# A four-layer graph block on eight cores: new instruction orders around GpSimd's root steps, and two block sums moved to constant diagonals

## The edit

The lists of calls of GpSimd, ScalarE, VectorE and TensorE are written anew; the steps in them are the same ones, but for the sum of b's blocks 2 and 3. There GpSimd forms Z * x3, and TensorE adds 3 * x3, Z * x3 and -(Z - 1) * n in a bank of pair a by products with three constant diagonals (3, 1 and -1), from which VectorE takes the statistics and the output. GpSimd makes the two new diagonals. The diff, cut to its core; the rest of it is order alone, and p is the pair, g the graph.

```diff
@@ -117,6 +117,8 @@
         bias_parts = sb("bias_parts", [P, SUMMED_ROWS, P], F32R)
         ident = sb("ident", [P, P])
         self_diag = sb("self_diag", [P, P])
+        three_diag = sb("three_diag", [P, P])
+        minus_diag = sb("minus_diag", [P, P])
         part_rows = sb("part_rows", [P, P], F32R)
         first_row = sb("first_row", [P, P], BF16)
         bn_var = sb("bn_var", [P, 2])
@@ -223,6 +225,15 @@
 
 
         STEPS = [(a, 0, 2), (a, 2, 4), (b, 0, 2), (b, 2, 3), (b, 3, 4)]
+
+        SUMMED = [(b, 2, 3), (b, 3, 4)]
+
+        def summed(p, lo, hi):
+            return SUMMED.index((p, lo, hi)) + 1
+
+        def sum_of(p, k):
+
+            return (a, b)[1 - p.k].bank[:, k, 0:P]
 
         def step(p, lo, hi):
             return STEPS.index((p, lo, hi)) + 1
@@ -330,6 +341,18 @@
                                             ALU.add)
                 op.then_inc(sem("adj_diag"), 1)
 
+            def sum_parameters():
+
+                pool.wait_ge(sem("ident"), 1)
+                pool.tensor_scalar(three_diag[:, :], ident[:, :], 3.0, None, ALU.mult)
+                pool.tensor_scalar(minus_diag[:, :], ident[:, :], -1.0, None, ALU.mult).then_inc(sem("sum_diags"), 1)
+
+            def old_product(p, lo, hi):
+
+                pool.wait_ge(sem("gates"), step(p, lo, hi))
+                pool.tensor_tensor(p.x_share[:, lo:hi, :], p.gates[:, lo:hi, P:2 * P], p.x3[:, lo:hi, :], ALU.mult)\
+                    .then_inc(sem("old_product"), 1)
+
             def conv_parameters():
 
                 def columns(first, count):
@@ -399,51 +422,54 @@
                 pool.tensor_tensor(first, first, second, ALU.mult).then_inc(sem("features"), 1)
 
 
+            ones(a)
             constants()
-            ones(a)
-            ones(b)
             bias_rows()
             zero_edges(a)
+            zero_edges(b)
             layer_parameters()
             add_self(a, 0)
+            add_self(a, 1)
+            ones(b)
             rsqrt(0, a, 0)
+            add_self(b, 0)
             rsqrt(0, a, 1)
-            add_self(a, 1)
-            add_self(b, 0)
+            add_self(b, 1)
             rsqrt(0, b, 0)
             rsqrt(0, b, 1)
-            add_self(b, 1)
+            sum_taps(0, 4)
             rsqrt(1, a, 0)
-            sum_taps(0, 4)
             rsqrt(1, a, 1)
-            conv_parameters()
             sum_taps(4, 8)
             low_weights(0)
             rsqrt(1, b, 0)
+            rsqrt(1, b, 1)
             low_weights(1)
+            conv_parameters()
             low_weights(2)
-            rsqrt(1, b, 1)
             low_weights(3)
+            low_weights(4)
+            low_weights(5)
             rsqrt(2, a, 0)
             rsqrt(2, a, 1)
-            low_weights(4)
-            low_weights(5)
+            sum_parameters()
             low_weights(6)
+            rsqrt(2, b, 0)
             low_weights(7)
+            rsqrt(2, b, 1)
+            low_weights(8)
+            low_weights(9)
             multiply_factors(a, "right")
-            low_weights(8)
-            zero_edges(b)
-            low_weights(9)
-            rsqrt(2, b, 0)
-            rsqrt(2, b, 1)
             multiply_factors(a, "left")
+            multiply_factors(b, "right")
             low_weights(10)
             low_weights(11)
+            multiply_factors(b, "left")
             low_weights(12)
-            multiply_factors(b, "right")
-            multiply_factors(b, "left")
             rsqrt3(a, 0, 2)
             rsqrt3(a, 2, 4)
+            old_product(b, 2, 3)
+            old_product(b, 3, 4)
             rsqrt3(b, 0, 2)
             rsqrt3(b, 2, 3)
             rsqrt3(b, 3, 4)
...
@@ -607,82 +633,82 @@
             hidden(a, 1)
             norm0(b)
             copy_u1(b, 0)
+            copy_u1(b, 1)
             high_weights(0)
-            copy_u1(b, 1)
             hidden(b, 0)
+            hidden(b, 1)
             norm1(a)
             copy_x2t(a, 0)
             copy_x2t(a, 1)
             copy_q(a, 0)
-            hidden(b, 1)
-            copy_q(a, 1)
             high_weights(1)
             high_weights(2)
+            copy_q(a, 1)
+            norm1(b)
+            copy_x2t(b, 0)
             high_weights(3)
             negate_max(a, 0)
+            copy_x2t(b, 1)
+            copy_q(b, 0)
+            negate_max(a, 1)
             exponentials(a, 0)
+            copy_q(b, 1)
             exponentials(a, 1)
-            negate_max(a, 1)
             exponentials(a, 2)
             exponentials(a, 3)
             copy_expo_t(a, 0)
+            high_weights(4)
+            negate_max(b, 0)
             copy_expo_t(a, 1)
-            high_weights(4)
-            norm1(b)
-            copy_x2t(b, 0)
+            exponentials(b, 0)
+            negate_max(b, 1)
             high_weights(5)
-            copy_x2t(b, 1)
-            copy_q(b, 0)
+            exponentials(b, 1)
+            exponentials(b, 2)
+            exponentials(b, 3)
+            copy_expo_t(b, 0)
             high_weights(6)
+            copy_expo_t(b, 1)
+            norm2(a)
+            high_x3(a)
             high_weights(7)
-            copy_q(b, 1)
+            copy_x3t(a)
+            hidden_conv(a)
             high_weights(8)
-            negate_max(b, 0)
-            norm2(a)
-            exponentials(b, 0)
-            high_x3(a)
-            exponentials(b, 1)
-            negate_max(b, 1)
-            exponentials(b, 2)
-            copy_expo_t(b, 0)
-            hidden_conv(a)
-            exponentials(b, 3)
+            high_weights(9)
+            norm2(b)
             features(a, "right0")
+            high_x3(b)
+            relu_msg(a)
             features(a, "right1")
-            high_weights(9)
-            copy_expo_t(b, 1)
-            copy_x3t(a)
+            copy_x3t(b)
+            features(a, "left0")
+            hidden_conv(b)
             high_features(a, "right")
+            features(a, "left1")
+            high_features(a, "left")
...
@@ -933,12 +959,18 @@
                 dve.tensor_tensor(p.y3[:, lo:hi, :], p.x_share[:, lo:hi, :], p.y3[:, lo:hi, :], ALU.subtract)\
                     .then_inc(sem("y3"), 1)
 
+            def y3_rows(p, lo, hi, i):
+                return sum_of(p, i) if (p, lo, hi) in SUMMED else p.y3[:, i, :]
+
             def statistics3(p, lo, hi):
 
                 count = step(p, lo, hi)
-                dve.wait_ge(sem("y3"), count)
+                if (p, lo, hi) in SUMMED:
+                    dve.wait_ge(sem("y3_sum"), summed(p, lo, hi))
+                else:
+                    dve.wait_ge(sem("y3"), count)
                 for i in range(lo, hi):
-                    op = dve.bn_stats(p.bn6[:, 3, i, :], p.y3[:, i, :])
+                    op = dve.bn_stats(p.bn6[:, 3, i, :], y3_rows(p, lo, hi, i))
                 op.then_inc(sem("bn6_3"), 1)
                 dve.wait_ge(sem("bn6_3"), count)
                 for i in range(lo, hi):
@@ -951,7 +983,7 @@
             def norm3(p, lo, hi):
                 dve.wait_ge(sem("rstd3"), step(p, lo, hi))
                 for i in range(lo, hi):
-                    dve.tensor_scalar(p.out[:, i, :], p.y3[:, i, :], p.stats[:, 3, i, 0:1], p.rstd[:, 3, i:i + 1],
+                    dve.tensor_scalar(p.out[:, i, :], y3_rows(p, lo, hi, i), p.stats[:, 3, i, 0:1], p.rstd[:, 3, i:i + 1],
                                       ALU.subtract, ALU.mult).then_inc(sem("out_rows"), 1)
 
 
@@ -966,108 +998,104 @@
             statistics0(a, 1)
             scaled_part(b, 0)
             residual0(b, 0)
+            statistics0(b, 0)
             scaled_part(b, 1)
-            statistics0(b, 0)
             residual0(b, 1)
             statistics0(b, 1)
             norm0(b)
             residual1(a, 0)
+            statistics1(a, 0)
             negative_mask(a)
-            statistics1(a, 0)
+            mask_adjacency(a)
             residual1(a, 1)
             statistics1(a, 1)
             norm1(a)
-            mask_adjacency(a)
-            mask_adjacency(b)
             residual1(b, 0)
             statistics1(b, 0)
-            weigh_scores(a, 0)
-            weigh_scores(a, 1)
             residual1(b, 1)
             statistics1(b, 1)
             norm1(b)
             negative_mask(b)
+            weigh_scores(a, 0)
+            weigh_scores(a, 1)
+            mask_adjacency(b)
+            weigh_scores(b, 0)
             invert_sums(a)
+            weigh_scores(b, 1)
             residual2(a, 0)
             statistics2(a, 0)
             residual2(a, 1)
             statistics2(a, 1)
-            weigh_scores(b, 0)
             norm2(a)
-            weigh_scores(b, 1)
+            invert_sums(b)
+            residual2(b, 0)
+            statistics2(b, 0)
+            residual2(b, 1)
             low_x3(a)
+            statistics2(b, 1)
             high_odd(a)
             low_odd(a)
+            norm2(b)
+            next_even_less_odd(a)
             even_less_odd(a)
-            invert_sums(b)
```

(238 more changed lines are left out.)

4 lines of the change are left out of this document (removed).

## The program it belongs to

```python
x = layernorm(x + prelu(adj @ (x @ W) + bias))                      # layer 0
h = relu(((1 + eps) * x + adj @ x) @ W1 + b1)                       # layer 1
x = layernorm(x + h @ W2 + b2)
sim = (x @ W) @ x.T * adj                                           # layer 2
x = layernorm(x + softmax(where(mask, sim, -1e30)) @ x)
# layer 3
h = relu(bn1(conv1(x)))                                             # 1 tap
x_conv = relu(bn2(conv2(h)) + x)                                    # 17 taps over the nodes
s = x @ w_se.T + b_se
A = exp(-squared_distances(s)) * adj
x_nmp = A @ relu(x @ w_msg.T + b_msg)
gi, gh = concat(x_conv, x_nmp) @ w_ih.T + b_ih, x @ w_hh.T + b_hh
r, z = sigmoid(gi_r + gh_r), sigmoid(gi_z + gh_z)
n = tanh(gi_n + r * gh_n)
x = layernorm(x + (1 - z) * n + z * x)
```

## Where the time went without the edit

| what | value |
|---|---|
| median time of three runs | 100.41 us |
| the profiled execution's own time | 100.08 us |
| its span on the slowest core (core 5) | 98.3 us |
| spans of the eight cores | 96.0 to 98.3 us |
| busy, share of the span: TensorE | 83.9 us, 85% |
| VectorE | 63.2 us, 64% |
| GpSimd | 52.0 us, 53% |
| ScalarE | 49.5 us, 50% |
| chain that ended last: TensorE, GpSimd, ScalarE, VectorE | 58%, 18%, 11%, 6% |

### Profiler output for the unedited kernel

The page is one execution under the profiler, slowest core; times in us unless marked ns, Lnnn a source line. Parts: engine busy times, 40 slices in busy tenths (PEclk is TensorE's granted clock), DMA queues, the critical chain, the costliest instruction groups (busy, mean ns, idle before and its releaser), DMA issues.

```text
span 98.3 us, 1555 instructions; the slowest of 8 cores (96.0 to 98.3 us)
## 1 busy us (share of the span) xinstructions
PE 83.9 (85%) x522; PEld 75.0 (76%) x522; DVE 63.2 (64%) x198; ACT 49.5 (50%) x116; POOL 52.0 (53%) x93
## 2 busy tenths in 40 slices
PE   3999897999369989879998999999999999999000
PEld 3986795998247867548998989999999999998000
DVE  0641897759900777762998066678437885889990
ACT  4003448184057899699991589736504512224200
POOL 6992339889989854795398960283200000220160
PEclk9999999999966999999999999999999999999995
DMA  3589998960000000000000000000000000002003
GB/s 39 166 188 327 287 335 308 296 263 24 0 3 0 0 3 0 0 0 7 0 0 0 0 0 0 7 0 0 0 0 0 0 7 0 0 26 84 0 0 107
DMA packets 2460, 6.08 MB, mean 62 GB/s; under 512 B 274, under 2 KB 1042, under 8 KB 2324
## 3 DMA queue, kind: packets, MB, share of 16 engines
q1 hardware_dynamic: 2448, 5.98, 19.7%
q10 hardware_dynamic: 4, 0.01, 0.1%
HBM read 5.46 MB, written 0.52 MB: 61 GB/s over the span
## 4 chain that ended last, share of the span: by engine, by line
PE 58%; POOL 18%; ACT 11%; DVE 6%; issue 4%; POOLq 1%
PE bank L1262 17%; PE bank L1302 13%; PE bank L1106 5%; ACT room L496 4%; POOL rstd L372 4%; PE bank L1098 4%; POOL minus_mean L369 3%; PE bank L1177 3%; POOL adj_diag L329 3%; PE bank L1112 2%; POOL w_lo L358 2%; PE bank L1192 2%; PE bank L1084 2%; PE bank L1210 2%; PE bank L1127 1%
## 5 line engine op out<-in xcount | busy, mean ns | idle before, releaser
L1262 PE MATMUL bank<-conv_h,w_hi 128*128 128x256 f32 x52 | 15.7, 303 | 0.3 <-POOL w_lo L358 0.3
L358 POOL TENSOR_TENSOR w_lo<-w_raw,w_hi 128x384 fp32r<-128x384 f32 (+1 forms) x13 | 12.7, 998 | 5.3 <-ACT w_hi L591 5.3
L383 POOL TENSOR_TENSOR rstd<-var_eps,minus_half 128x2 f32<-128x2 f32 (+1 forms) x5 | 3.4, 672 | 22.7 <-DVE var_eps L948 22.7
L1262 PE MATMUL bank<-conv_l,w_hi 128*128 128x256 f32 x52 | 14.7, 283 | 0.0
L1262 PE MATMUL bank<-conv_h,w_lo 128*128 128x256 f32 x52 | 14.7, 283 | 0.0
L1262 PEld LDWEIGHTS bank<-conv_h,w_hi 128*128 128x128 f32 x52 | 9.8, 189 | 0.6 <-POOL w_lo L358 0.4
L1262 PEld LDWEIGHTS bank<-conv_h,w_lo 128*128 128x128 f32 x52 | 9.8, 189 | 0.1
L1262 PEld LDWEIGHTS bank<-conv_l,w_hi 128*128 128x128 f32 x52 | 9.8, 189 | 0.0
L372 POOL TENSOR_TENSOR rstd<-var_eps,minus_half 128x2 f32<-128x2 f32 x12 | 9.1, 758 | 0.5
L399 POOL TENSOR_TENSOR room<-room 96x512 f32<-96x512 f32 x4 | 5.7, 1416 | 4.6 <-ACT room L545 4.6
L797 DVE CUSTOM_DVE_ANT_0 room<-bank,weights 128x256 f32<-128x256 f32 x8 | 3.1, 422 | 6.4 <-PE bank L1192 6.3
(11 more groups left out here) (146 smaller groups left out, 246.9 us busy)
## 6 DMA issues: line engine op xcount, KB each, us to landing
x_adjt<-in_x_adj_t SPq DMA_DIRECT2D x4, 384.0 KB, 6.8
w_raw<-in_w_split SPq DMA_DIRECT2D x1, 1280.0 KB, 12.4
adj<-in_adj SPq DMA_DIRECT2D x2, 512.0 KB, 11.4
w_raw<-in_w_split SPq DMA_DIRECT2D x1, 576.0 KB, 14.6
mask<-in_mask SPq DMA_DIRECT2D x2, 256.0 KB, 11.1
out_x<-room SPq DMA_DIRECT2D x3, 128.0 KB, 1.7
w_all<-in_w_full SPq DMA_DIRECT2D x1, 320.0 KB, 8.8
out_x<-room SPq DMA_DIRECT2D x2, 64.0 KB, 1.7
```

Of the source, the lines that this page charges most:

```text
L358: pool.tensor_tensor(w_lo[:, lo * P:hi * P], w_raw[:, lo * P:hi * P], w_hi[:, lo * P:hi * P].bitcast(F32), ALU.subtract).then_inc(sem("w_p ...
L1262: op = pe.matmul(out.rearrange("p (g n) -> p g n", g=2), block_of(wp, w), part[which][:, :, k:k + half], start=(at == 0 and n == 0), stop= ...
```

## On the chip

Run time went down by 3.1%.

The kernel after takes 97.6 us (97.24 to 97.81 over four runs) against 100.7 us for the kernel before in the same comparison: a ratio of 0.9688, 95% interval 0.962 to 0.9755. That is 3.1 us less. The profiled execution took 97.63 us, with spans of 94.5 to 95.8 us on the eight cores (before: 96.0 to 98.3 us).

What follows compares the result with a forecast made beforehand. Before 56 us a chain between TensorE, ScalarE, VectorE and GpSimd bounds the kernel, then gapless TensorE until 91 us, then a tail of about 5 us. 100.4 - 2.4 - 1.5 + 0.7 + 1.5 - 0.2 = 98.5 us, range 96.6 to 100.9.

Steps and rivals of the forecast that it cites:

- TensorE's hole goes: Layer 1, before 56 us: moving VectorE's predicated copies off GpSimd's slow negation of means removes TensorE's 2.49 us idle; -2.4 us.
- TensorE's clock no longer falls behind the hole: In two 10 us stretches with mean clocks 0.90 and 0.93: 3.4 us at the low level costs about 1.7; counted -1.5 us.
- TensorE's warm-up products start later: At the start: the fill of ones now precedes identity and warm-up, +0.9 us, perhaps 0.2 caught up; counted +0.7 us.
- Less work for TensorE beside pair a's third norm: At a's third norm and first convolution: b's attention no longer spread between a's convolution steps; +1.5 us, an estimate.
- A shorter tail by the products with constant diagonals: In the tail: two steps of 0.28 us leave VectorE for TensorE, but a norm of a moves in; -0.2 us.
- The forecast's strongest way to a slower kernel: TensorE waits for b's softmax and a's third norm in turn, clock falls there; 4 us, about 101.8 us; slower 0.13.

## Afterwards

### Why the prediction was right on the direction and the cause, and too small on the gain

The main cause is one collision. In the kernel before, VectorE's four predicated copies (2.58 us) fall on a root step of GpSimd, the normalization's (variance + eps) to the power -1/2 with the small steps around it, and one small step of GpSimd takes 2.47 us instead of 0.22. TensorE has nothing to do for 2.49 us, and on three of eight cores its clock falls behind it; the slowest core sets the time. Moving the copies alone in the kernel before gave 98.35 us against 100.34, 2.0 us; putting them back alone in the kernel after took it from 97.6 to 99.76 us, 2.2 us. The whole change gained 3.1 us, from 100.7 to 97.6 us; the forecast was 98.5 us from 100.4.

- **TensorE's hole goes, -2.4 us in the forecast.** It measured 2.49 us and is gone. The reading of the slow step as stalled by the copies is borne out: with the copies elsewhere the same step takes 0.22 us, and the step that meets them is slow each time, whichever it is (a power 3.10 us instead of 0.71, another power 1.83 us on four cores and 1.21 on the other four). The Trainium skill, GPSIMD Engine Reference, section 1 Specifications, says that GpSimd's SBUF interfaces are shared with VectorE, with contention when a VectorE instruction has two SBUF inputs; the predicated copies read two tensors in SBUF, and the traces agree. The traces show that the two collide, not through which part of the chip.
- **TensorE's clock no longer falls behind the hole, -1.5 us.** TensorE's busy time up to the last gate product fell by 1.5 us for the same products, and in the kernel before the stretch behind the hole takes 5.9 to 6.1 us on the cores with a fall and 4.6 us on those without, 1.3 to 1.5 us less. Filling the hole with idle products in the kernel before brought 1.3 us with the hole still there. What the forecast had not seen is that this holds on the slowest cores alone: the other five cores of the kernel before had the same hole and no fall. The Trainium skill, TensorE: Matmul & The Clock Gate, section "What's actually happening", has 1.2 GHz for an idle and 2.4 GHz for a busy engine; the 46 and 57 products that two cores did in the same 12 us, at mean granted clocks of 0.86 and 1.00, agree in kind.
- **TensorE's warm-up products start later, +0.7 us.** They did begin 0.90 us later (2.45 against 1.55 us), and TensorE's idle time up to 20 us grew by 1.2 us, with nothing caught up. But the reading that the warm-up alone holds the start was too simple: with the identity put first again in the new order the kernel took 98.72 us, not less. There the bias rows were ready at 6.63 us in place of 5.13, after the warm-up's end at 6.19, and two cores were some 1.5 us longer. What the late warm-up costs alone stays open.
- **Less work for TensorE beside pair a's third norm, +1.5 us.** This is the step that failed. It was said that with b's attention no longer spread between a's convolution steps, TensorE would wait 1.5 us more. The waits came (0.69 us at 43.3 us and 0.67 us at 48.1 us), but others went (0.29, 0.26, 0.61 and 0.26 us before), and the idle time from 30 us on grew by 0.2 us only. That term was oversized by 1.3 us and had no row under it. And 0.67 us of what did come is not its mechanism, since that wait is gone without the constant diagonals.
- **A shorter tail by the products with constant diagonals, -0.2 us.** The tail didn't get shorter: 7.3 us before, 7.4 us after. These products carried nothing of the gain: without them the kernel took 97.26 us. The forecast left out that GpSimd makes the diagonals in 1.0 us of the chain, ahead of b's third root step.

The sum of the forecast's terms was -1.9 us. On the slowest cores of the two profiles the same terms measure -2.5 - 1.5 + 1.2 + 0.2 + 0.1 = -2.5 us, which is their difference in span (98.3 to 95.8) and in the time of the profiled executions (100.08 to 97.63); the rest of the 3.1 us is that the profiled execution of before was one of its shorter ones (its median is 100.7 us in that comparison). So the forecast's terms miss by 0.5 us at the start and 0.3 us at the tail on one side and by 1.3 us beside a's third norm on the other; that they partly cancel is luck.

The forecast's strongest way to a slower kernel had TensorE's clock fall beside a's third norm instead. No core of the profiled execution after shows a fall. Its 101.8 us doesn't come out of its own terms either: the sum without the 1.5 us, and with 4 us more, is 101.0 us.

Of the 0.8 us that the kernel after has over the kernel before with only the copies moved (97.6 against 98.35 us), some 0.6 us can be b's second hole: with the copies alone moved, four of the cores wait 1.07 to 1.10 us there and take about 0.6 us more from the first hole to the end than the four that wait 0.44 to 0.46. This is a comparison of cores and not an experiment. The try to take that hole away, with b's copies earlier still, gave 99.5 us: they stalled two other steps of GpSimd (0.73 and 0.53 us in place of 0.20 each), TensorE waited 0.90 us for the exponentials, and on five cores its clock fell again. What the new orders give beyond this stays open.

### What to carry to other kernels

Look for a small GpSimd step that takes ten times what its neighbours take, and see which VectorE instruction covers it; then place that instruction where GpSimd has no step that others wait for. Count a hole of TensorE twice, once as waiting and once for the clock behind it, and look at every core, since the fall comes on some cores only and the slowest one sets the time. Check a new place for such instructions against every step of GpSimd there, the unimportant ones too: moved ahead to take away one wait of 1.09 us, the copies stalled two small parameter steps, and the kernel became 1.2 us slower.

### What the runs showed of the hardware that was not expected

- The same program with the same hole of 2.5 us keeps TensorE's clock on some cores and loses it on others of the same execution (five and three in the profiled one). With the hole filled by products nobody reads, no core lost it.
- The length of the single hole doesn't tell whether the clock falls: with waits of 0.90, 0.29 and 1.09 us (the copies alone moved), or of 1.23 and 0.39 us (the copies put back in the kernel after), no core fell, and with 0.89, 0.90 and 0.29 us five of eight did. What tells these apart was not settled.
- A GpSimd step on 128 x 2 values can wait until a whole row of predicated copies is through: 2.47 us beside four copies of 2.58 us in all, 3.10 us beside 2.62, 1.83 us beside two copies of 1.35 us. But it doesn't always: with the copies alone moved, the same step beside the same two copies took 1.83 us on four cores and 1.21 us on the other four, and in the kernel after a power took 1.02 us beside 1.38 us and ended before them. What decides was not settled.
- The 20 warm-up products take 3.9 us on some cores and 4.6 us on others of one execution of the kernel after, and the four products behind them 1.02 us on core 3 and 1.50 on core 2, while the granted clock reads 1.00 on both. So the cores are apart before any hole, and their spans (94.5 and 95.8 us) keep the difference.
